# Diagonal and bias terms of two graph convolutions: from GpSimd and VectorE additions to TensorE products

## Chip, cores and metric

One core of a Trainium2 chip (trn2). The metric is device microseconds of one execution; lower is better. A profiled execution also gives a span, from its first to its last instruction.

## What is computed

All node features are fp32, 4096 x 128; `adj` is 4096 x 4096.

```python
h = relu(layernorm(x));  x = x + (adj.T @ h) / adj.sum(0)[:, None]          # message
h = relu(layernorm(x));  x = x + relu(S1 @ h @ W1)                          # convolution 1
h = relu(layernorm(x));  x = x + relu(S2 @ (h @ W2.T + b))                  # convolution 2
h = relu(layernorm(x))                                                      # then three rounds of
v = mlp_uv(adj @ u);  u = mlp_vu(adj @ v)                                   # two 3-layer MLPs
```

`S1` and `S2` are `d[:, None] * (adj + I) * d[None, :]` with `d` the inverse root of the row sums. The identity inside both is what the change is about, and the bias `b` of convolution 2.

## The kernel before

**Tiling.** A pass over `adj` is cut into four superchunks (`s` = 0 to 3) of 1024 output columns, each of 32 pieces (`k`) of 128 x 1024. Pass 0 is the message. Passes 1 and 2 are the convolutions, passes 3 and up the MLP stage. Four of the 32 pieces (`KEPT` = 7, 15, 23, 31) stay in SBUF from pass 1 on; the other 28 are streamed by SyncE into a ring of seven slots in every pass.

**A piece.** From pass 1 on, ScalarE rounds a piece to fp32r (`hi`, line 406), VectorE takes the rest (`lo`, line 610), and TensorE does six products of 512 columns into two PSUM banks: two of `h_lo` with `hi` (line 858), two of `h_hi` with `hi` (line 861), two of `h_hi` with `lo` (line 871). `hi` and `lo` have four buffers each; both engines wait for `pieces_used`, which TensorE raises with its last product of a piece. SyncE refills a ring slot when `lo_ready` says that VectorE has read it.

**The tail.** What is left of superchunk `s` (products with the small weights, transposes, layer norm) is spread over the pieces of superchunk `s + 1`, each step at a piece index in the tables `tails`, one of two halves `h` after the other. So the tails of convolution 1 run in superchunks 1 to 3 of pass 1 and 0 of pass 2; those of convolution 2 in superchunks 1 to 3 of pass 2 and 0 of pass 3. In a convolution tail TensorE does `weigh` (line 887) or `turn` (line 880), `turn_norm` (line 894) and `second_weight` (line 901) or `first_uv_weight` (line 908), four products or transposes of 128 columns each for a half; an fp32 product is two instructions in the trace, a transpose one.

**The identity.** For a streamed piece `k` that crosses the diagonal of superchunk `s` (`diagonal(s)`, seven in each), GpSimd adds the identity to the 128 x 128 block in the ring (`add_identity`, line 801) when the load has landed, and ScalarE waits for `diag_added` in place of the load. GpSimd's order is written out by hand: the additions stand between its `inv_root` steps (line 759), which give the layer norm its inverse roots. For the kept pieces, which are read in later passes too, TensorE adds two products against the rounded identity `ident_r` (line 867), `h_lo` and `h_hi`, ahead of its wait for `lo`.

**The bias.** After `second_weight` VectorE adds `b`, which is held on all partitions, from PSUM into `cols` (`add_bias`, line 674). ScalarE then scales it (`scale_hw`, line 429).

**Order.** Each engine's program is built by `whole_program`, which names the superchunks in order; a pass in `unrolled` is written out, another is a loop over its middle superchunks. Here ScalarE and TensorE have passes 0, 1 and 2 written out.

Of the kernel before, what the change touches and what calls it, by code (L numbers as in the profile page):

```python
# [5 lines left out]
F32 = mybir.dt.float32  # L6
F32R = mybir.dt.float32r
# [5 lines left out]
P = 128  # L13
# [31 lines left out]
def build(nc, x, adj, adj_t, w_l1, w_l2t, b_l2, mlp_w, mlp_b, out):  # L45
    with ExitStack() as ctx:
        def sb(name, shape, dt=F32):
            return ctx.enter_context(nc.sbuf_tensor(name, shape, dt))

        def sem(name):  # L50
            return ctx.enter_context(nc.semaphore(name))
# [16 lines left out]
        wl2 = sb("wl2", [P, P])  # L68
        bl2 = sb("bl2", [P, P])
        mw = sb("mw", [P, 6, P])  # L70
        mb = sb("mb", [P, 6])
        ident = sb("ident", [P, P])
        ident_r = sb("ident_r", [P, P], F32R)
        stats = sb("stats", [P, 2, TH, 6])
        mean_var = sb("mean_var", [P, 2, TH, 2])
# [40 lines left out]
        w_landed = sem("w_landed")  # L116
        diag_added = sem("diag_added")
        bias_added = sems("bias_added", 2)
        ident_zeroed = sem("ident_zeroed")
# [146 lines left out]

        def diagonal(s):

            return [k for k in range(s * 2 * TH, (s + 1) * 2 * TH) if k not in KEPT]

        def diagonal_count(p, k):

            return (p - 1) * (KT - len(KEPT)) + STREAMED.index(k) + 1

        def load_x(eng, j):
# [63 lines left out]
        def _(eng):  # L339
            eng.wait_ge(ident_made, 1)  # L340
            eng.activation(ident_r[:, :], ident[:, :], ACT.Copy).then_inc(consts_rounded, 1)
            load_x(eng, 1)
            load_x(eng, 2)
# [39 lines left out]
            def superchunk(G, p, s, steps):  # L383
                def sum_rows(k):
                    n = G * PER + k
                    eng.wait_ge(ring_landed[n % RING], 16 * (n // RING + 1))
                    if n >= HI:
                        eng.wait_ge(row_summed, n - HI + 1)
                    eng.activation(hi[:, k % HI, :], ring[:, n % RING, :], ACT.Copy,  # L389
                                   accum_out=row_part[:, k, s:s + 1]).then_inc(row_summed, 1)  # L390

                def bulk(k):
                    n = G * PER + k
                    if p in (1, 2) and k in diagonal(s):

                        eng.wait_ge(diag_added, diagonal_count(p, k))
                    elif k not in KEPT:
                        eng.wait_ge(ring_landed[ring_slot(k)], 16 * ring_count(G, k))
                    elif p == 1:
                        eng.wait_ge(kept_landed[s * len(KEPT) + KEPT.index(k)], 16)  # L400

                    if isinstance(G, int) and n < FIRST + HI:
                        eng.wait_ge(row_summed, n - HI + 1)
                    else:
                        eng.wait_ge(pieces_used, n - HI + 1)
                    eng.activation(hi[:, k % HI, :], piece_source(k, s, G), ACT.Copy).then_inc(hi_ready, 1)  # L406
                run(sum_rows if p == 0 else bulk, steps)
# [13 lines left out]
            def scale_hw(end):  # L421
                def step(h, G, s):

                    eng.wait_ge(bias_added[h], G - SC + 1)
                    t0 = tile0(G, s, h)
                    for q in range(TH):
                        to = rows[:, h, q, :] if end else \
                            h_next[:, bass.ds(t0 + q, 1), :].rearrange("p a f -> p (a f)")
                        op = eng.activation(to, cols[:, h, q, :], ACT.Copy, scale=d_inv2[:, bass.ds(t0 + q, 1)])
                    op.then_inc(conv_next_ready[h], 1)  # L430
                return step
# [84 lines left out]
            def weights_here():  # L516
                eng.wait_ge(w_landed, 16 * WEIGHT_LOADS)

            whole_program(eng, superchunk, tails, refill, weights_here, lambda: None, unrolled=(0, 1, 2))


        @block.vector
        def _(eng):
            eng.memset(h0[:, :, P:P + 1], 1.0).then_inc(consts_made, 1)
            eng.memset(minus_half[:, :], -0.5).then_inc(consts_made, 1)

# [143 lines left out]

            def add_bias(h, G, s):

                eng.wait_ge(hw_done[h], G - SC + 1)
                eng.tensor_tensor(cols[:, h, :, :], tail(h).rearrange("p (q f) -> p q f", q=TH),
                                  bl2[:, :].unsqueeze(1).to_broadcast([P, TH, P]), ALU.add)\
                   .then_inc(bias_added[h], 1)

            def stats_after(h, G, s):
# [42 lines left out]

            def conv(*more):
                return lambda G, s: slots([(7, 15, add_conv), (8, 16, stats_after), (9, 17, aggr_after),
                                           (11, 20, norm_after(True)), *more], G, s)

            def conv_end(*more):
                return lambda G, s: slots([(7, 13, add_conv), (8, 14, stats_after), (9, 15, aggr_after),
                                           (11, 17, norm_after(True)), *more], G, s)

# [3 lines left out]
                    message(True, (18, 25, end_lo))(G, s), {1: [lambda: weigh_degrees(HALVES - 1)]}),  # L733
                "conv1": conv((17, 26, add_bias)), "conv1_end": conv_end((17, 23, add_bias), (20, 26, end_lo)),
                "conv2": conv(), "conv2_end": conv_end((20, 26, tail_lo)),
                "uv": mlp(), "uv_end": mlp((21, 23, tail_lo)),
# [4 lines left out]
            refill["message"] = refilled_message  # L741
            def weights_here():
                eng.wait_ge(w_landed, 16 * WEIGHT_LOADS)

            whole_program(eng, superchunk, tails, refill, weights_here, lambda: None)


        @block.gpsimd
        def _(eng):
# [3 lines left out]
                              base=0, pattern=[[-1, P]], channel_multiplier=1).then_inc(ident_made, 1)  # L753
            eng.wait_ge(consts_made, 2)

# [14 lines left out]
            eng.dma_start(wl2[:, :], w_l2t).then_inc(w_landed, 16)  # L770
            eng.dma_start(bl2[:, :], b_l2.partition_broadcast(P)).then_inc(w_landed, 16)
            for i in range(6):
# [23 lines left out]

            def add_identity(p, k):

                eng.wait_ge(ring_landed[ring_slot(k)], 16 * ring_count(p * SC + k // (2 * TH), k))
                own = ring[:, ring_slot(k), (k % (2 * TH)) * P:(k % (2 * TH) + 1) * P]  # L800
                eng.tensor_tensor(own, own, ident[:, :], ALU.add).then_inc(diag_added, 1)  # L801

            for p in (1, 2):
                for s in range(SC):
                    G = p * SC + s - 1

                    first = {0: len(diagonal(s)), 1: TH}.get(s, 0)
                    second = 0 if s == SC - 1 else len(diagonal(s))
                    for k in diagonal(s)[:first]:
                        add_identity(p, k)  # L810
                    inv_root(0, norm_turn(G), rstd[:, 0, :])
                    for k in diagonal(s)[first:second]:
                        add_identity(p, k)
                    inv_root(1, norm_turn(G), rstd[:, 1, :])
                    for k in diagonal(s)[max(first, second):]:
                        add_identity(p, k)
            for h in range(2):
                inv_root(h, norm_turn(3 * SC - 1), rstd[:, h, :])


        @block.tensor
        def _(eng):
            eng.wait_ge(consts_rounded, 1)

            def superchunk(G, p, s, steps):
# [17 lines left out]
                def bulk(k):  # L843
# [16 lines left out]
                    for h in range(2):  # L860
                        eng.matmul(acc(s % 2, h), a[:, k, :], hi[:, k % HI, h * BANK:(h + 1) * BANK],  # L861
                                   start=False, stop=False)
                    if p in (1, 2) and k in KEPT and k // (2 * TH) == s:

                        c = (k % TH) * P
                        for w in (b, a):
                            eng.matmul(acc(s % 2, k // TH % 2, c, c + P), w[:, k, :], ident_r[:, :],
                                       start=False, stop=False)
# [28 lines left out]
            def second_weight(h, G, s):  # L897

                eng.wait_ge(norm_t_copied[h], G - SC + 1)
                for q in range(TH):  # L900
                    op = eng.matmul(tail(h, q), cols[:, h, q, :], wl2[:, :], start=True, stop=True)
                op.then_inc(hw_done[h], 1)
# [48 lines left out]
            def weights_here():  # L951
                eng.wait_ge(w_landed, 16 * WEIGHT_LOADS)

            nothing = dict.fromkeys(("message", "conv1", "conv2", "uv", "vu"), lambda base: {})
# [27 lines left out]
```

## Time and profile before

| | us |
|---|---|
| median of 3 runs | 1628.31 |
| lowest, highest | 1627.49, 1630.55 |
| the profiled execution, its own time | 1627.49 |
| its span | 1625.7 |
| TensorE busy | 1601.0 |
| VectorE busy | 1290.2 |
| ScalarE busy | 1247.6 |
| GpSimd busy | 127.2 |

The granted TensorE clock was 1.000 over the span. PE is TensorE's products, PEld its weight loads, DVE VectorE, ACT ScalarE, POOL GpSimd. The ends of products are modelled and overlap, so prices of products are read from start to start. A busy time is an average over stages; the convolution passes lie between 238 and 679 us.

### The profile page before, as it was taken

The page shows a single profiled execution, that of the slowest core. Times are in us where ns is not written, and L with a number is a line of the kernel's source. Part 1 is how long each engine was busy: PE and PEld are TensorE (multiplying, and loading weights), DVE is VectorE, ACT ScalarE, POOL GpSimd, SP SyncE. Part 2 cuts the span into 40 slices and gives each one's busy share as a digit, 9 for nine tenths or more (in the row PEclk, how much of TensorE's full clock was granted, in tenths as well). Part 3 has the DMA queues.
Part 4 walks back from the last instruction along what each step waited for, and adds up shares of the span by engine and source line. Part 5 has one row for each costly group of instructions (what it writes and reads, how often), then busy time and mean ns, then how long its engine had stood idle before and what let it go on. Part 6 is the DMA issues. An engine that isn't in the chain of part 4 may idle for free.

```text
span 1625.7 us, 26690 instructions
## 1 busy us (share of the span) xinstructions
PE 1601.0 (98%) x8176; PEld 1331.3 (82%) x8176; DVE 1290.2 (79%) x1650; ACT 1247.6 (77%) x1528; POOL 127.2 (8%) x117
## 2 busy tenths in 40 slices
PE   7999999999999999999999999999999999999998
PEld 7999996888788887877778877778877788877786
DVE  4202139999999999988988889888898888988896
ACT  6766777778787787877887778777787777877775
POOL 2200131120402303000000000000000000000000
PEclk9999999999999999999999999999999999999999
DMA  9998989888888898888888888888888888889994
GB/s 319 354 324 320 323 319 357 309 312 292 279 299 308 302 311 303 313 293 295 310 307 304 295 294 297 308 284 302 289 295 313 297 309 301 295 293 306 320 328 147
DMA packets 142670, 492.76 MB, mean 303 GB/s; under 512 B 15441, under 2 KB 23633, under 8 KB 142561
## 3 DMA queue, kind: packets, MB, share of 16 engines
q1 hardware_dynamic: 134160, 486.86, 86.3%
q10 hardware_dynamic: 7920, 3.93, 0.8%
q8 instruction: 58, 0.95, 0.2%
q0 software_dynamic: 480, 0.59, 0.1%
q14 instruction: 52, 0.42, 0.1%
HBM read 489.23 MB, written 2.10 MB: 302 GB/s over the span
## 4 chain that ended last, share of the span: by engine, by line
PE 73%; DVE 5%; issue 2%; ACT 2%; POOL 1%; DMA 1%; DVEq 0%; ACTq 0%; SPq 0%
PE ps L871 22%; PE ps L858 22%; PE ps L861 22%; PE ps L914 4%; DVE lo L610 3%; PE ps L930 2%; DMA ring<-in_adj_t 1%; ACT hi L406 1%; POOL ring L801 1%; DVE stats L530 1%; DVE rows L553 0%; PE ps L908 0%; PE ps L887 0%; PE ps L894 0%; POOL rstd L759 0%
## 5 line engine op out<-in xcount | busy, mean ns | idle before, releaser
L610 DVE TENSOR_TENSOR lo<-ring,hi 128x1024 fp32r<-128x1024 f32 x784 | 945.0, 1226 | 123.0 <-ACT hi L406 91.0
L406 ACT ACTIVATE hi<-ring 128x1024 fp32r<-128x1024 f32 x784 | 825.0, 1059 | 251.9 <-PE ps L871 222.8
L858 PE MATMUL ps<-hi,h_lo 128*128 128x512 f32 x1792 | 592.9, 412 | 2.8 <-ACT hi L406 2.8
L871 PE MATMUL ps<-lo,h_hi 128*128 128x512 f32 x1792 | 556.7, 392 | 6.2 <-DVE lo L610 5.6
L861 PE MATMUL ps<-hi,h_hi 128*128 128x512 f32 x1792 | 553.4, 390 | 0.0
L858 PEld LDWEIGHTS ps<-hi,h_lo 128*128 128x128 f32 x1792 | 330.1, 188 | 98.6 <-issue 39.8
L871 PEld LDWEIGHTS ps<-lo,h_hi 128*128 128x128 f32 x1792 | 332.8, 188 | 86.6 <-DVE lo L610 18.0
L861 PEld LDWEIGHTS ps<-hi,h_hi 128*128 128x128 f32 x1792 | 336.3, 188 | 73.0
L839 PE MATMUL ps<-kept,ring 128*128 128x129 f32 x2048 | 231.8, 277 | 8.4 <-ACT kept L354 8.4
L839 PEld LDWEIGHTS ps<-kept,ring 128*128 128x128 f32 x2048 | 231.6, 194 | 8.3 <-issue 8.3
L389 ACT ACTIVATE hi<-ring 128x1024 fp32r<-128x1024 f32 x128 | 134.9, 1054 | 67.3 <-DMA ring<-in_adj 63.4
L610 DVE TENSOR_TENSOR lo<-kept,hi 128x1024 fp32r<-128x1024 f32 x112 | 137.1, 1224 | 20.2 <-PE ps L871 9.9
L406 ACT ACTIVATE hi<-kept 128x1024 fp32r<-128x1024 f32 (+1 forms) x112 | 118.8, 1060 | 29.5 <-PE ps L871 28.3
L704 DVE SCALAR_TENSOR_TENSOR rows<-cols 128x512 f32<-128x512 f32 x120 | 82.1, 685 | 6.3 <-ACT cols L475 6.3
L475 ACT ACTIVATE cols<-ps,mb 128x512 f32<-128x512 f32 (+1 forms) x120 | 80.5, 672 | 7.1 <-PE ps L871 4.3
L914 PE MATMUL ps<-rows,mw 128*128 128x512 f32 x160 | 81.4, 592 | 2.1 <-DVE rows L704 2.1
L759 POOL TENSOR_TENSOR rstd<-var_eps,minus_half 128x4 f32<-128x4 f32 x32 | 46.1, 1440 | 378.0 <-DVE var_eps L547 378.0
L801 POOL TENSOR_TENSOR ring<-ring,ident 128x128 f32<-128x128 f32 x56 | 59.3, 1074 | 75.4 <-DMA ring<-in_adj_t 75.1
L617 DVE RECIPROCAL inv_raw<-ps 128x4 f32<-128x4 f32 x8 | 1.4, 177 | 70.6 <-PE ps L839 70.6
L643 DVE TENSOR_REDUCE row_sum<-row_part 128x4 f32<-128x16 f32 x8 | 1.4, 169 | 62.0 <-ACT hi L389 62.0
L561 DVE SCALAR_TENSOR_TENSOR h_lo<-h_next,h_hi 128x512 fp32r<-128x512 f32 x42 | 29.0, 690 | 15.6 <-ACT h_hi L347 15.6
L914 PEld LDWEIGHTS ps<-rows,mw 128*128 128x128 f32 x160 | 29.8, 188 | 10.4 <-DVE rows L704 4.3
(71 smaller groups left out, 463.8 us busy)
## 6 DMA issues: line engine op xcount, KB each, us to landing
ring<-in_adj_t SPq DMA_DIRECT2D x784, 512.0 KB, 5.2
ring<-in_adj SPq DMA_DIRECT2D x128, 512.0 KB, 5.7
kept<-in_adj_t SPq DMA_DIRECT2D x16, 512.0 KB, 7.0
out<-xs ACTq DMA_DIRECT2D x8, 256.0 KB, 4.8
xs<-in_x ACTq DMA_DIRECT2D x7, 256.0 KB, 8.0
xs<-in_x SPq DMA_DIRECT2D x1, 256.0 KB, 3.0
mw<-in_L_gnn_uv_W POOLq DMA_DIRECT2D x3, 64.0 KB, 5.6
mw<-in_L_gnn_vu_W POOLq DMA_DIRECT2D x3, 64.0 KB, 5.4
```

The source lines that it names most:

```text
L389: eng.activation(hi[:, k % HI, :], ring[:, n % RING, :], ACT.Copy, accum_out=row_part[:, k, s:s + 1]).then_inc(row_summed, 1)
L406: eng.activation(hi[:, k % HI, :], piece_source(k, s, G), ACT.Copy).then_inc(hi_ready, 1)
L475: op = eng.activation(cols[:, h, :, :].rearrange("p q f -> p (q f)"), acc(s % 2, h) if i == 0 else tail(h), ACT.Identity, bias=mb[:, b:b + 1])
L610: eng.tensor_tensor(lo[:, k % LO, :], piece_source(k, s, G), hi[:, k % HI, :].bitcast(F32), ALU.subtract).then_inc(lo_ready, 1)
L704: eng.scalar_tensor_tensor(out=rows[:, h, :, :], in0=v, scalar=SLOPE, in1=v, op0=ALU.mult, op1=ALU.max).then_inc(act_ready[i][h], 1)
L759: eng.tensor_tensor(to, var_eps[:, h, :], minus_half[:, 0:TH], ALU.pow)\
L801: eng.tensor_tensor(own, own, ident[:, :], ALU.add).then_inc(diag_added, 1)
L839: op = eng.matmul(nodes(s % 2, j), ring[:, n % RING, j * P:(j + 1) * P], h0[:, k, :], start=k == 0 and j % 2 == 0, stop=k == KT - 1, skip_ ...
L858: eng.matmul(acc(s % 2, h), b[:, k, :], hi[:, k % HI, h * BANK:(h + 1) * BANK], start=first, stop=False)
L861: eng.matmul(acc(s % 2, h), a[:, k, :], hi[:, k % HI, h * BANK:(h + 1) * BANK], start=False, stop=False)
L871: op = eng.matmul(acc(s % 2, h), a[:, k, :], lo[:, k % LO, h * BANK:(h + 1) * BANK], start=False, stop=last)
L914: eng.matmul(tail(h), mw[:, 3 * kind + i, :], rows[:, h, :, :].rearrange("p q f -> p (q f)"), start=True, stop=True).then_inc(lin_done[i - ...
```

## The change

The identity's additions leave GpSimd, `diagonal` and its counts go, and TensorE does the two products against `ident_r` for all 32 diagonal pieces of passes 1 and 2. `add_bias` leaves VectorE: the bias is loaded as one row, split into a rounded and a rest part (`bl2_hi` by ScalarE, `bl2_lo` by VectorE, once), and TensorE adds both to each group of 128 columns with a product of one contraction row against a row of ones. ScalarE scales straight from PSUM. GpSimd's `inv_root` steps become a loop, and ScalarE's pass 2 is no longer written out.

```diff
@@ scalar
             eng.activation(ident_r[:, :], ident[:, :], ACT.Copy).then_inc(consts_rounded, 1)
+            eng.wait_ge(consts_made, 2)
+            eng.activation(ones_r[:, :], ones_f[:, :], ACT.Copy).then_inc(consts_rounded, 1)
...
-                    if p in (1, 2) and k in diagonal(s):
-
-                        eng.wait_ge(diag_added, diagonal_count(p, k))
-                    elif k not in KEPT:
+                    if k not in KEPT:
                         eng.wait_ge(ring_landed[ring_slot(k)], 16 * ring_count(G, k))
...
-                    eng.wait_ge(bias_added[h], G - SC + 1)
+                    eng.wait_ge(hw_done[h], G - SC + 1)
...
-                        op = eng.activation(to, cols[:, h, q, :], ACT.Copy, scale=d_inv2[:, bass.ds(t0 + q, 1)])
+                        op = eng.activation(to, tail(h, q), ACT.Identity, scale=d_inv2[:, bass.ds(t0 + q, 1)])
...
             def weights_here():
                 eng.wait_ge(w_landed, 16 * WEIGHT_LOADS)
-
-            whole_program(eng, superchunk, tails, refill, weights_here, lambda: None, unrolled=(0, 1, 2))
+                eng.activation(bl2_hi[:, :], bl2[:, :], ACT.Copy).then_inc(bias_split, 1)
+
+            whole_program(eng, superchunk, tails, refill, weights_here, lambda: None, unrolled=(0, 1))
@@ vector
             eng.memset(h0[:, :, P:P + 1], 1.0).then_inc(consts_made, 1)
+            eng.memset(ones_f[:, :], 1.0).then_inc(consts_made, 1)
...
-            def add_bias(h, G, s):
-
-                eng.wait_ge(hw_done[h], G - SC + 1)
-                eng.tensor_tensor(cols[:, h, :, :], tail(h).rearrange("p (q f) -> p q f", q=TH),
-                                  bl2[:, :].unsqueeze(1).to_broadcast([P, TH, P]), ALU.add)\
-                   .then_inc(bias_added[h], 1)
...
-                "conv1": conv((17, 26, add_bias)), "conv1_end": conv_end((17, 23, add_bias), (20, 26, end_lo)),
-                "conv2": conv(), "conv2_end": conv_end((20, 26, tail_lo)),
+                "conv1": conv, "conv1_end": conv_end(end_lo),
+                "conv2": conv, "conv2_end": conv_end(tail_lo),
...
+            def split_bias():
+                eng.wait_ge(bias_split, 1)
+                eng.tensor_tensor(bl2_lo[:, :], bl2[:, :], bl2_hi[:, :].bitcast(F32), ALU.subtract)\
+                   .then_inc(bias_split, 1)
@@ gpsimd
-            eng.wait_ge(consts_made, 2)
+            eng.wait_ge(consts_made, 3)
...
-            eng.dma_start(bl2[:, :], b_l2.partition_broadcast(P)).then_inc(w_landed, 16)
+            eng.dma_start(bl2[:, :], b_l2.rearrange("(a f) -> a f", a=1)).then_inc(w_landed, 16)
...
-            def add_identity(p, k):
-
-                eng.wait_ge(ring_landed[ring_slot(k)], 16 * ring_count(p * SC + k // (2 * TH), k))
-                own = ring[:, ring_slot(k), (k % (2 * TH)) * P:(k % (2 * TH) + 1) * P]
-                eng.tensor_tensor(own, own, ident[:, :], ALU.add).then_inc(diag_added, 1)
...
+            with eng.Fori(SC - 1, 3 * SC) as G:
+                for h in range(2):
+                    inv_root(h, norm_turn(G), rstd[:, h, :])
@@ tensor
-            eng.wait_ge(consts_rounded, 1)
+            eng.wait_ge(consts_rounded, 2)
...
-                    if p in (1, 2) and k in KEPT and k // (2 * TH) == s:
+                    if p in (1, 2) and k // (2 * TH) == s:
...
-                    op = eng.matmul(tail(h, q), cols[:, h, q, :], wl2[:, :], start=True, stop=True)
+                    eng.matmul(tail(h, q), cols[:, h, q, :], wl2[:, :], start=True, stop=False)
+                    eng.matmul(tail(h, q), ones_r[0:1, :], bl2_hi[:, :], start=False, stop=False)
+                    op = eng.matmul(tail(h, q), ones_r[0:1, :], bl2_lo[:, :], start=False, stop=True)
                 op.then_inc(hw_done[h], 1)
...
             def weights_here():
                 eng.wait_ge(w_landed, 16 * WEIGHT_LOADS)
+                eng.wait_ge(bias_split, 2)
```

## Rows read from the trace of the kernel before

**Rows 1.** The page, parts 1 and 4: TensorE busy, and the chain that ended last by line.

```profile
PE 1601.0 (98%) x8176; PEld 1331.3 (82%) x8176; DVE 1290.2 (79%) x1650; ACT 1247.6 (77%) x1528; POOL 127.2 (8%) x117
...
PE ps L871 22%; PE ps L858 22%; PE ps L861 22%; PE ps L914 4%; DVE lo L610 3%; PE ps L930 2%; DMA ring<-in_adj_t 1%; ACT hi L406 1%; POOL ring L801 1%; DVE stats L530 1%; DVE rows L553 0%; PE ps L908 0%; PE ps L887 0%; PE ps L894 0%; POOL rstd L759 0%
```

**Rows 2.** Busy time by stretch; columns as the heading row, us and counts.

```profile
core 0: us, PE busy (x) PEld busy (x) DVE busy (x) ACT busy (x) POOL busy (x), PEclk, DMA share, GB/s
238.00:285.96 47.96, 45.33 (x198) 34.21 (x197) 45.81 (x78) 35.99 (x43) 7.34 (x7) 1.00 0.96 350
285.96:484.78 198.82, 196.34 (x938) 161.16 (x937) 187.89 (x265) 159.66 (x217) 44.38 (x36) 1.00 0.87 297
484.78:678.91 194.13, 192.37 (x903) 156.95 (x902) 182.34 (x258) 154.71 (x190) 38.50 (x29) 1.00 0.88 305
678.91:874.75 195.84, 195.84 (x865) 157.33 (x864) 171.22 (x161) 155.27 (x166) 0.00 (x0) 1.00 0.87 302
```

**Rows 3.** TensorE in order of time at a diagonal pair: start, duration, what.

```profile
632.28 0.62 PE L858 MATMUL ps<-hi,h_lo 128*128 128x512 f32 x2
...
634.54 0.22 PE L867 MATMUL ps<-ident_r,h_lo 128*128 128x128 f32 x1
634.60 0.28 PE L867 MATMUL ps<-ident_r,h_hi 128*128 128x128 f32 x1
634.72 0.68 PE L871 MATMUL ps<-lo,h_hi 128*128 128x512 f32 x2
635.23 0.63 PE L858 MATMUL ps<-hi,h_lo 128*128 128x512 f32 x2
```

**Rows 4.** TensorE in order of time at two tail groups.

```profile
293.86 1.05 PE L887 MATMUL ps<-wl,cols 128*128 128x128 f32 x8
294.67 0.71 PE L858 MATMUL ps<-hi,h_lo 128*128 128x512 f32 x2
295.21 0.62 PE L861 MATMUL ps<-hi,h_hi 128*128 128x512 f32 x2
...
492.68 0.60 PE L880 MATMUL ps<-ident,cols 128*128 128x128 f32 x4
493.04 0.71 PE L858 MATMUL ps<-hi,h_lo 128*128 128x512 f32 x2
493.59 0.63 PE L861 MATMUL ps<-hi,h_hi 128*128 128x512 f32 x2
```

**Rows 5.** Waits from 286 to 679 us: total us, times, longest us.

```profile
ACT hi L406 <- POOL ring L801: 20.6, 6, 4.0
DVE lo L610 <- ACT hi L406: 11.1, 20, 1.4
PEld ps L871 <- DVE lo L610: 11.0, 25, 1.2
```

**Rows 6.** Groups by line and shape: busy us, mean ns, idle before and its releaser.

```profile
L801 POOL TENSOR_TENSOR ring<-ring,ident 128x128 f32<-128x128 f32 x56 | 59.3, 1074 | 75.4 <-DMA ring<-in_adj_t 75.1
...
L463 ACT ACTIVATE cols<-ps,deg_pow 128x128 f32<-128x128 f32 x32 | 9.0, 361 | 0.0
...
L429 ACT ACTIVATE h_next<-cols,d_inv 128x128 f32<-128x128 f32 x24 | 7.7, 390 | 7.9 <-DVE cols L674 7.9
...
L674 DVE TENSOR_TENSOR cols<-ps,bl 128x512 f32<-128x512 f32 x8 | 5.5, 686 | 0.9 <-PE ps L901 0.9
...
L867 PE MATMUL ps<-ident_r,h_lo 128*128 128x128 f32 x8 | 1.8, 223 | 0.0
```

**Rows 7.** All engines in order of time where pass 1 begins.

```profile
229.81 10.32 PE L839 MATMUL ps<-kept,ring 128*128 128x129 f32 x91
...
237.55 3.90 ACT L406 ACTIVATE hi<-ring 128x1024 fp32r<-128x1024 f32 x4 [2.76 <-issue]
...
250.20 1.06 ACT L406 ACTIVATE hi<-ring 128x1024 fp32r<-128x1024 f32 x1 [1.21 <-DMA ring<-in_adj_t]
...
256.02 0.73 PE L871 MATMUL ps<-lo,h_hi 128*128 128x512 f32 x2 [0.40 <-DVE lo L610]
```

More of the change, by code:

```diff
@@ L68, in build @@
         wl2 = sb("wl2", [P, P])
-        bl2 = sb("bl2", [P, P])
+        bl2 = sb("bl2", [1, P])
+        bl2_hi = sb("bl2_hi", [1, P], F32R)
+        bl2_lo = sb("bl2_lo", [1, P], F32R)
         mw = sb("mw", [P, 6, P])
@@ L73, in build @@
         ident_r = sb("ident_r", [P, P], F32R)
+        ones_r = sb("ones_r", [P, P], F32R)
+        ones_f = sb("ones_f", [P, P])
         stats = sb("stats", [P, 2, TH, 6])
@@ L116, in build @@
         w_landed = sem("w_landed")
-        diag_added = sem("diag_added")
-        bias_added = sems("bias_added", 2)
+        bias_split = sem("bias_split")
         ident_zeroed = sem("ident_zeroed")
@@ L265, in ring_count @@
             return (G - SC) * (len(STREAMED) // RING) + (FIRST + STREAMED.index(k)) // RING + 1
[L267 to L273, printed above, removed]
         def load_x(eng, j):
@@ L720, in message, with conv, conv_end @@
                                            (11, 17, aggr_after), (13, 20, norm_after(direct)), *more], G, s)
[L722 to L726, printed above, removed]
+            def conv(G, s):
+                return slots([(7, 15, add_conv), (8, 16, stats_after), (9, 17, aggr_after),
+                              (11, 20, norm_after(True))], G, s)
+            def conv_end(lo):
                 return lambda G, s: slots([(7, 13, add_conv), (8, 14, stats_after), (9, 15, aggr_after),
-                                           (11, 17, norm_after(True)), *more], G, s)
+                                           (11, 17, norm_after(True)), (20, 26, lo)], G, s)
             tails = {
@@ L741, in _ @@
             refill["message"] = refilled_message
-            def weights_here():
-                eng.wait_ge(w_landed, 16 * WEIGHT_LOADS)
-            whole_program(eng, superchunk, tails, refill, weights_here, lambda: None)
+            def split_bias():
+                eng.wait_ge(bias_split, 1)
+                eng.tensor_tensor(bl2_lo[:, :], bl2[:, :], bl2_hi[:, :].bitcast(F32), ALU.subtract)\
+                   .then_inc(bias_split, 1)
+            whole_program(eng, superchunk, tails, refill, split_bias, lambda: None)
         @block.gpsimd
@@ L795, in _ @@
                 inv_root_degrees(j)
-            def add_identity(p, k):
-                eng.wait_ge(ring_landed[ring_slot(k)], 16 * ring_count(p * SC + k // (2 * TH), k))
-                own = ring[:, ring_slot(k), (k % (2 * TH)) * P:(k % (2 * TH) + 1) * P]
-                eng.tensor_tensor(own, own, ident[:, :], ALU.add).then_inc(diag_added, 1)
[L803 to L818, printed above, removed]
+            with eng.Fori(SC - 1, 3 * SC) as G:
+                for h in range(2):
+                    inv_root(h, norm_turn(G), rstd[:, h, :])
         @block.tensor
         def _(eng):
-            eng.wait_ge(consts_rounded, 1)
+            eng.wait_ge(consts_rounded, 2)
             def superchunk(G, p, s, steps):
```

## Prediction

> **What bounds the kernel now.** I read the page first. TensorE is busy 98% of the span and the chain that ended last is mostly its three bulk lines, 858, 861 and 871 [rows 1]; the reader is to see that nothing else comes near it over the whole program. The change touches only the two convolution passes, so the second view is busy time by stretch [rows 2]. The cuts are starts of every 32nd copy of line 406 (ScalarE's rounded piece), so a stretch is one superchunk or several: the first is superchunk 0 of pass 1, the second the four superchunks in which the tails of the first convolution run, the third the four of the second, the fourth four of the MLP stage. In the second and third TensorE is busy 196.34 of 198.82 us and 192.37 of 194.13 us, and VectorE 187.89 and 182.34 us: both engines are nearly full. In the MLP stage TensorE has no gap at all (195.84 of 195.84) and VectorE has much room (171.22). So in the convolution passes TensorE is the bound, with VectorE some 5% behind it, and a wait on one piece shows up in TensorE now and then.
>
> The third view is TensorE in order of time, for prices [rows 3, 4]. From 632.28 to 634.54 us ten products of 512 columns start: 0.226 us each, so a piece of six takes 1.36 us. I use starts because the modelled ends overlap. Four full fp32 products of a tail (eight instructions) hold the queue from 293.86 to 294.67 us, and the two products after them take 0.54 us in place of 0.45, so 0.90 us in all; four transposes take 0.36 us and the same 0.09, so 0.45.
>
> With that I work out what TensorE needs from 285.96 to 678.91 us (the second and third stretch, 392.95 us [rows 2]): 8 superchunks of 32 pieces of six products, 1536 x 0.226 = 347.1; 24 groups of four products, 21.6; 24 groups of four transposes, 10.8; 7 pairs of diagonal products at 0.24 (below), 1.7. Sum 381.2 us. The other 11.7 us are stalls; that is all that can be won in these two stretches.
>
> The fourth view is the waits there [rows 5]: ScalarE waited 20.6 us for GpSimd's diagonal add, VectorE 11.1 us for ScalarE and the weight load of line 871 11.0 us for VectorE's low part. That is the chain the change cuts, damped at each step by the four buffers of hi and lo.
>
> **The change, part by part.**
>
> *Diagonal off GpSimd.* The 56 adds of line 801, 59.3 us of GpSimd [rows 6], go, and with them ScalarE's wait for them. GpSimd isn't in the chain otherwise.
>
> *Diagonal onto TensorE.* Each pass now has 32 pairs of 128-column products against the rounded identity, where it had 4: 56 pairs more. The pair exists in the trace: starts at 634.54 and 634.60, line 871 at 634.72, line 858 at 635.23 [rows 3]. From 634.54 to 635.23 is 0.69 us, less two ordinary products (0.45) leaves 0.24 us a pair. It is more than two times the 0.06 between the pair's starts, which I read as weight loads that no long product covers.
>
> Seven of the 56 lie in superchunk 0 of pass 1, on pieces 0 to 6. There TensorE is busy with the first pass until about 240.1 us, ScalarE's first piece came at 237.55, and piece 8 waits for a DMA until 250.20 us [rows 7]; after it TensorE waits for VectorE again and again (256.02, and 2.6 us idle over the stretch [rows 2, 7]). Those loads queue for slots that TensorE frees at the end of the first pass, not for GpSimd. So I cost these seven at nothing: the work that hides them is the VectorE-bound stretch behind piece 8. Without that cover they cost 7 x 0.24 = 1.7 us. For the same reason the 2.76 us that ScalarE waited ahead of its first piece is worth nothing: TensorE wasn't free. The other 49 pairs lie where TensorE is the bound: 49 x 0.24 = 11.8 us.
>
> *Bias onto TensorE.* The eight additions of line 674 (5.5 us of VectorE) go; line 901 gets two products of one contraction row for each of its 32 groups of 128 columns, so 64 products. No row shows a product of one row. Bounds: 0.058 us each if only columns count (the pair's 0.06), 3.7 us in all; 0.112 if they are paced like the tail's own instructions (0.90 / 8), 7.2 us. I take 0.112, since they stand among exactly those instructions and each brings a weight load of its own, as every product does (8176 of each [rows 1]).
>
> By the Trainium skill, "TensorEngine Tiling (Array Packing)", section Key Properties, changing the tiling mode drains TensorE; a product of one row could be put in a smaller row tile than its neighbours. By that rule the sum grows to 1649.5, worked out from rows under the rivals.
>
> *ScalarE's scaling* now reads PSUM and waits for the product itself: line 429 took 390 ns from SBUF and line 463, scaling from PSUM, 361 ns [rows 6]. No cost, and the 7.9 us for which line 429 waited for VectorE's addition go; ScalarE has 39 us in 198.82 free, so that wins nothing of itself.
>
> *Set-up.* One memset, one rounding of the ones and the split of the bias: the rounding is in ScalarE's idle time at the start, the split between ScalarE's last sum and TensorE's end of the first pass, covered by the 10.32 us of line 839 that run to 240.1 [rows 7]; without cover about 1.2 us together (an estimate: four small operations, none longer than the 0.36 us of line 463's [rows 6]). The wait on the split stands in front of TensorE's first piece and ends about 5 us before TensorE gets there.
>
> *Loops.* ScalarE's second convolution pass becomes a loop like the one it runs in the MLP stage. There TensorE shows no gap and ScalarE is busy 155.27 of 195.84 us [rows 2], so nothing: the free 40 us cover it. Were that room gone, the loop's own instructions would show; no row prices them, and the MLP stretch bounds them at the gaps it has, none.
>
> *What comes back.* VectorE loses 5.5 us in the second stretch while TensorE's work grows by 28 pairs and the bias, some 14 us: VectorE's 187.89 becomes about 182.4 of some 208. In the third, 21 pairs (5 us) are added to 194.13, VectorE stays at 182.34. Both move towards the MLP stage's ratio (171.22 of 195.84), where TensorE doesn't stall. So most of the 11.7 us go; what should stay is the last superchunk of each pass, where VectorE also splits the next operand, and transposes that wait for the normalisation. I take 8 of 11.7.
>
> Sum: + 11.8 + 7.2 - 8 = +11.0 us on the profiled execution's 1627.49: 1638.5. That execution is the fastest of the three runs, 0.8 us below the median, so for a median I say 1639 us. Lowest by these bounds: 11.8 + 3.7 - 11.7 = +3.8, 1632. Highest: 11.8 + 1.7 + 7.2 = +20.7, 1649.
>
> **The rivals.**
>
> *Drains.* If each switch between a full product and one of one row drains the array: a 128-column product of line 867 takes 223 ns to its end [rows 6] while the next may start after 0.06, so up to 0.163 a switch, two for each of 32 groups: 10.4 us more, 1649.5. For it: these are the only products of one row, so no row speaks of them. Against it: mixed lines (867 among 861 and 871) show no such cost [rows 3], but all of them are of 128 rows. The Trainium skill's sentence above bears on this; no run here shows it.
>
> *The stalls stay.* If they came from VectorE alone and not from GpSimd, few come back: up to 1649 as above. Against: the 20.6 us of waits for GpSimd, and VectorE's new room.
>
> *TensorE's additions fit into its gaps.* If a small product costs only its columns, 0.058, then 162 products (98 + 64) cost 9.4 us against 11.7 us of stalls that go: -2.3, 1626; and if the 2.76 us ahead of the first piece count too, 1623, which is faster. It decides below 11.7 / 162 = 0.072 us a product. For it: starts 0.06 apart within a pair. Against: the measured whole of the pair, 0.24 us.
>
> **How the numbers follow.** TensorE-bound as summed: 0.63; drains: 0.19; stalls stay: 0.05; additions fit: 0.13, of which 0.08 within 0.2% (3.3 us, about what a measurement here can tell from no change) and 0.05 below it. So faster 0.05, same 0.08, slower 0.87. The range runs from the lowest bound, 1632, to the drains, 1650.
>
> **What would show it.** Stretches with first-convolution tails near 52 us for each superchunk (49.7 before), second ones near 49 (48.5), superchunk 0 unchanged near 48; a start-to-start cost of 0.24 for each pair; eight fp32 instructions and eight of the bias in about 1.8 us; ScalarE's wait for line 801 gone and the waits of line 871 on VectorE under 4 us. Wrong would be: bias groups of 2.5 us and more (drains), stalls as many as before, or gains in superchunk 0.

## The result and the profile after

The changed kernel takes 1652.89 us (median of 4 runs, 1651.38 to 1654.79) where the kernel before took 1627.90: ratio 1.0155, 95% interval 1.0144 to 1.0168, 25.0 us slower. The forecast was 1639 us in 1632 to 1650: slower, as said, but by more than twice as much, and outside the range.

Busy time by stretch of the changed kernel, cut at the same pieces as [rows 2] (columns as there):

```profile
235.35:285.50 50.15, 48.58 (x236) 38.87 (x236) 45.81 (x83) 36.79 (x43) 5.53 (x3) 1.00 0.93 349
285.50:506.83 221.33, 221.33 (x1057) 182.70 (x1056) 182.40 (x258) 163.92 (x216) 15.95 (x8) 0.98 0.81 271
506.83:703.20 196.37, 195.81 (x945) 162.49 (x944) 180.60 (x257) 156.88 (x190) 15.95 (x8) 1.00 0.87 298
```
Superchunk 0 of pass 1 still ends at 285.5 us (285.96 before). The second stretch, with the tails of the first convolution, has grown from 198.82 to 221.33 us; the third from 194.13 to 196.37; the MLP stretch behind it (703.20 to 899.04, again 195.84 us) has not moved. The spans of the two profiles differ by 26.3 us (1652.0 and 1625.7); 22.5 of them lie in the four superchunks that carry the bias, and some 2 us where the round loop turns, near 1100 us (the last experiment). TensorE is now busy in every microsecond of the second stretch, with VectorE at 182.40: the profile shows no gap there, and TensorE has more to do. The granted clock is 0.98 in it, which [rows 2] never showed.

The waits of the two convolution stretches (286 to 703 us):

```profile
ACT hi L400 <- PE ps L843: 81.6, 214, 1.7
DVE lo L606 <- ACT hi L400: 42.2, 56, 4.2
...
PEld ps L843 <- DVE lo L606: 2.1, 5, 0.8
```
ScalarE's wait for GpSimd (20.6 us in [rows 5]) is gone, and the weight load of line 843 (871 before) waits 2.1 us for VectorE in place of 11.0. The chain of stalls is gone, as intended; whether the change cut it or a busier TensorE covers it is taken up under the second experiment. VectorE now waits for ScalarE far longer (42.2 us against 11.1), and ScalarE for TensorE's last product of a piece (81.6 us, line 843; 46.9 before, line 871): TensorE, behind both, is slower to hand back buffers. ScalarE waits 10.9 us for the last bias product (line 875), as it had waited for VectorE's addition.

A diagonal pair, and then a bias group of the first convolution, TensorE in order of time:

```profile
302.70 0.63 PE L830 MATMUL ps<-hi,h_lo 128*128 128x512 f32 x2
...
303.63 0.22 PE L839 MATMUL ps<-ident_r,h_lo 128*128 128x128 f32 x1
...
304.31 0.63 PE L830 MATMUL ps<-hi,h_lo 128*128 128x512 f32 x2
```
```profile
331.19 0.38 PE L873 MATMUL ps<-wl,cols 128*128 128x128 f32 x2
331.50 0.32 PE L874 MATMUL ps<-bl_hi,ones_r 1*128 1x128 f32 x1
331.66 0.27 PE L875 MATMUL ps<-bl_lo,ones_r 1*128 1x128 f32 x1
331.86 0.49 PE L873 MATMUL ps<-wl,cols 128*128 128x128 f32 x2
...
334.20 0.73 PE L830 MATMUL ps<-hi,h_lo 128*128 128x512 f32 x2
334.77 0.62 PE L833 MATMUL ps<-hi,h_hi 128*128 128x512 f32 x2
```
The piece with a pair lasts from 302.70 to 304.31, 1.61 us, against 1.36 for one without: 0.25 us a pair. The bias group holds the queue from 331.19 to 334.20, 3.01 us, and the products behind it take 0.57 us in place of 0.45: 3.1 us, where the four products alone took 0.90 in [rows 4]. One group of 128 columns, line 873 to line 873, takes 0.78 us on average (331.86 to 334.20 is three of them). So the eight products of one row cost 2.2 us, 0.28 us each, not 0.112. "1*128" beside lines 874 and 875 is the part of the array in use. A group of 2.5 us and more was the prediction's own sign of being wrong, by the drains.

Behind two of the eight groups the clock falls. Busy time and granted clock (the number after POOL's) around 482 and 496 us, and TensorE in order of time at the first of the two:

```profile
478.00:482.00 4.00, 4.00 (x22) 3.07 (x20) 4.00 (x8) 2.03 (x2) 1.53 (x1) 1.00 0.59 186
482.00:485.60 3.60, 3.60 (x10) 2.80 (x10) 1.10 (x1) 1.75 (x5) 0.00 (x0) 0.53 0.85 289
...
495.70:499.20 3.50, 3.50 (x10) 2.74 (x9) 0.01 (x1) 2.04 (x6) 0.00 (x0) 0.51 0.77 281
```
```profile
482.03 1.16 PE L830 MATMUL ps<-hi,h_lo 128*128 128x512 f32 x2
482.99 1.05 PE L833 MATMUL ps<-hi,h_hi 128*128 128x512 f32 x2
483.84 1.05 PE L843 MATMUL ps<-lo,h_hi 128*128 128x512 f32 x2
```
In both stretches the clock granted is about half, the 1.2 GHz level, for some 3.5 us; the profile shows no gap of TensorE ahead of them (4.00 of 4.00 us busy), and what it did was a bias group. Two products of 512 columns take 0.85 us there (482.99 to 483.84), in place of 0.45. No product waited for data, so in the chain this looks like plain TensorE work. In all 23 recorded runs of the changed kernel the mean granted clock over the span is 0.996 or 0.997; in the runs of the kernel before it is mostly 0.998 or more (0.997 to 1.000). So the profile with its falls is no exception.

Put together for the second stretch, with the prices above: 192.6 us of TensorE's work as it was (by the prediction's prices 768 products of 512 columns, 16 groups of four products, 8 of four transposes and 4 pairs; the other 6.2 of the 198.82 us were stalls), 28 pairs 7.0, eight bias groups 17.7, the two falls of the clock some 3 (priced below): 220 of the 221.33 us.

### The profile page after: what moved, and what is told of

It is laid out like the page before. It is cut to its first block, busy times and chain, and to the rows that moved or that the text cites. A ratio compares the mean times of both kernels' runs of the same rounds, so it can differ in the third digit from the quotient of the medians.

```text
span 1652.0 us, 27065 instructions
## 1 busy us (share of the span) xinstructions
PE 1631.6 (99%) x8352; PEld 1361.5 (82%) x8352; DVE 1282.5 (78%) x1644; ACT 1254.6 (76%) x1530; POOL 71.9 (4%) x61
## 4 chain that ended last, share of the span: by engine, by line
PE 96%; DVE 2%; DMA 1%; issue 1%; ACT 1%; POOL 0%; ACTq 0%; DVEq 0%; POOLq 0%
PE ps L843 24%; PE ps L830 24%; PE ps L833 24%; PE ps L811 14%; PE ps L888 4%; PE ps L904 2%; DMA ring<-in_adj_t 1%; DVE lo L606 1%; PE ps L873 1%; PE ps L839 1%; PE ps L874 0%; PE ps L859 0%; PE ps L882 0%; PE ps L866 0%; ACT hi L400 0%
## 5 line engine op out<-in xcount | busy, mean ns | idle before, releaser
L750 POOL TENSOR_TENSOR rstd<-var_eps,minus_half 128x4 f32<-128x4 f32 x32 | 49.9, 1561 | 534.2 <-DVE var_eps L543 534.2
L888 PEld LDWEIGHTS ps<-rows,mw 128*128 128x128 f32 x160 | 29.8, 188 | 10.4 <-DVE rows L693 4.3
L904 PEld LDWEIGHTS ps<-mw,rows 128*128 128x128 f32 x256 | 33.5, 191 | 2.5
```

The lines of the kernel that those rows point to most:

```text
L750: eng.tensor_tensor(to, var_eps[:, h, :], minus_half[:, 0:TH], ALU.pow)\
L888: eng.matmul(tail(h), mw[:, 3 * kind + i, :], rows[:, h, :, :].rearrange("p q f -> p (q f)"), start=True, stop=True).then_inc(lin_done[i - ...
L904: op = eng.matmul(tail(h, q), rows[:, h, q, :], mw[:, 3 * kind, :], start=True, stop=True)
```

## The experiments

**Only the diagonal moves** (bias back on VectorE):

```diff
-                    eng.matmul(tail(h, q), cols[:, h, q, :], wl2[:, :], start=True, stop=False)
-                    eng.matmul(tail(h, q), ones_r[0:1, :], bl2_hi[:, :], start=False, stop=False)
-                    op = eng.matmul(tail(h, q), ones_r[0:1, :], bl2_lo[:, :], start=False, stop=True)
+                    op = eng.matmul(tail(h, q), cols[:, h, q, :], wl2[:, :], start=True, stop=True)
...
+                "conv1": conv((17, 26, add_bias)), "conv1_end": conv_end((17, 23, add_bias), (20, 26, end_lo)),
```

> Only the diagonal moves to TensorE; the bias stays VectorE's addition (line and wait as before). Theory A (the bias groups carry the miss): 49 pairs at 0.24 us cost 11.8 us, some 8 of the 11.7 us of stalls come back, so 1631 to 1633 us, and the granted clock stays at 1.000. Theory B (the pairs carry the miss): 1642 us or more.

1634.41 us, ratio 1.0049 (1.0032 to 1.0065), 7 us slower.

```profile
285.53:487.33 201.80, 200.95 (x993) 168.46 (x992) 185.65 (x266) 162.67 (x216) 12.95 (x8) 1.00 0.86 295
487.33:683.95 196.62, 196.02 (x945) 162.36 (x944) 180.67 (x257) 156.94 (x190) 15.00 (x8) 1.00 0.87 300
```
The two stretches take 201.80 and 196.62 us, 3.0 and 2.5 more than before, which is theory A's size; the clock stays at 1.00 in both. The total is 1.4 us above the range of the expectation, of which about 1 us lies behind the turn of the round loop (the last experiment). The pairs do not carry the miss.

**Only the bias moves** (diagonal back on GpSimd, `add_identity` as before):

```diff
-                    if p in (1, 2) and k // (2 * TH) == s:
+                    if p in (1, 2) and k in KEPT and k // (2 * TH) == s:
```

> Only the bias moves to TensorE; the diagonal stays with GpSimd. Theory A: eight groups of 3.0 us in place of 0.9, 17 us, with a little back from VectorE's 5.5 us, so 1643 to 1648 us, more if the granted clock falls behind a group again. Theory B: 7 us, 1635 us.

1648.91 us, ratio 1.0130 (1.0113 to 1.0147), 21.5 us slower. Theory A, a little above its range; and four stretches at the lower clock, each behind a bias group. The first of them, and the whole second stretch:

```profile
317.30:320.80 3.50, 3.50 (x9) 2.72 (x9) 2.53 (x3) 1.88 (x5) 2.05 (x1) 0.51 0.79 245
285.98:503.85 217.87, 217.87 (x1002) 178.65 (x1001) 186.28 (x258) 162.40 (x216) 45.07 (x36) 0.97 0.81 274
```
The bias alone brings the falls of the clock, and how many there are differs between kernels with the same groups (two in the changed kernel, four here).

The second line holds something more. 192.6 us of old work, 17.7 for the bias and four falls at 1.6 us (priced below) make 216.6, so of the 6.2 us of stalls only about 1.3 are left in this stretch, though GpSimd's additions are all still there. So stalls also go when TensorE has more to do, without the additions being taken away.

**All 128 contraction rows** (the bias in row 0 of 128, the other rows zero):

```diff
-                    eng.matmul(tail(h, q), ones_r[0:1, :], bl2_hi[:, :], start=False, stop=False)
-                    op = eng.matmul(tail(h, q), ones_r[0:1, :], bl2_lo[:, :], start=False, stop=True)
+                    eng.matmul(tail(h, q), ones_r[0:BR, :], bl2_hi[:, :], start=False, stop=False)
+                    op = eng.matmul(tail(h, q), ones_r[0:BR, :], bl2_lo[:, :], start=False, stop=True)
```

> The changed kernel, but the ones and the split bias fill all 128 contraction rows (the bias in row 0, zeros below), so all products have 128 rows; counts, columns and order as they were. Theory A1 (the change of rows makes the array drain): a group falls from 3.0 to 1.8 us, 8 x 1.2 = 10 us less, and 3 to 5 us more if the clock stays up: 1638 to 1643 us. Theory A2 (the mixing of fp32 and fp32r products costs, whatever their rows): groups stay at 3.0 us, 1650 us and more.

1639.07 us, ratio 1.0076 (1.0059 to 1.0093): 13.8 us faster than the changed kernel, with the same products, columns and order.

```profile
329.26 0.38 PE L877 MATMUL ps<-wl,cols 128*128 128x128 f32 x2
329.40 0.30 PE L878 MATMUL ps<-bl_hi,ones_r 128*128 128x128 f32 x1
329.54 0.28 PE L879 MATMUL ps<-bl_lo,ones_r 128*128 128x128 f32 x1
329.65 0.44 PE L877 MATMUL ps<-wl,cols 128*128 128x128 f32 x2
...
330.99 0.68 PE L834 MATMUL ps<-hi,h_lo 128*128 128x512 f32 x2
```
```profile
284.92:492.35 207.43, 207.43 (x1057) 175.79 (x1056) 182.10 (x258) 163.66 (x216) 15.95 (x8) 1.00 0.85 288
```
The group lasts from 329.26 to 330.99, 1.73 us in place of 3.01. The second stretch is 207.43 us, 13.9 less than in the changed kernel, and its clock is 1.00. Theory A2 falls: fp32 and fp32r alternate here exactly as before. A1 holds so far; that a product of one row costs by itself (A3, below) is still open. The change of rows costs (3.01 - 1.73) / 8 = 0.16 us each time, two times for each of 32 groups of columns; the 0.163 of the prediction's rival, read from line 867's 223 ns [rows 6], was its size.

**One wide product for a half**:

```diff
+                eng.matmul(tail(h), ones_r[0:1, :], bl2_hi[:, :], start=True, stop=False, skip_group_check=True)
+                eng.matmul(tail(h), ones_r[0:1, :], bl2_lo[:, :], start=False, stop=False, skip_group_check=True)
                 for q in range(TH):
-                    eng.matmul(tail(h, q), cols[:, h, q, :], wl2[:, :], start=True, stop=False)
...
+                    op = eng.matmul(tail(h, q), cols[:, h, q, :], wl2[:, :], start=False, stop=q == TH - 1, skip_group_check=True)
```

> The changed kernel, but the bias is added for a whole half at once: two products of one row and 512 columns stand ahead of the four full products, so a group has two changes of rows in place of eight. Theory A1 and A2 both: 0.9 + 0.45 + two changes at about 0.2 us, 1.8 us a group, 1638 to 1643 us. If each product of one row cost its 0.28 us over the pace wherever it stands (theory A3), 1.9 us a group too, but with the extra on the two wide products and not on the full products behind them.

1639.13 us, ratio 1.0069 (1.0052 to 1.0085).

```profile
328.76 0.61 PE L844 MATMUL ps<-lo,h_hi 128*128 128x512 f32 x2
329.31 0.50 PE L873 MATMUL ps<-bl_hi,ones_r 1*128 1x512 f32 x1
329.65 0.39 PE L874 MATMUL ps<-bl_lo,ones_r 1*128 1x512 f32 x1
329.97 1.16 PE L876 MATMUL ps<-wl,cols 128*128 128x128 f32 x8
330.88 0.71 PE L831 MATMUL ps<-hi,h_lo 128*128 128x512 f32 x2
```
By the pace of line 844 the first wide product should start at 329.21; it starts at 329.31. The next two starts are 0.34 and 0.32 us on, in place of 0.226, and the four full products take 0.91 in place of 0.81. So each of the four steps around the two wide products is about 0.1 us late, 0.4 us for one change of rows there and one back. That the group came to the expected time doesn't tell A1 from A3; the weight loads in the same trace do:

```profile
329.31 0.18 PEld L873 LDWEIGHTS ps<-bl_hi,ones_r 1*128 1x128 f32 x1 [0.35 <-issue]
329.41 0.18 PEld L874 LDWEIGHTS ps<-bl_lo,ones_r 1*128 1x128 f32 x1
329.97 0.30 PEld L876 LDWEIGHTS ps<-wl,cols 128*128 128x128 f32 x2 [0.37 <-issue]
```
At both changes of rows the load starts only when its product does (329.31 and 329.97). The load of line 874, with one row like the one before it, starts 0.24 us ahead of its product (329.41 and 329.65). In the changed kernel likewise: the loads at the two changes start with their products (331.50 and 331.86), and from line 874 to line 875, with no change between, is 0.16 us against 0.14 with 128 rows. So the delay goes with the change, not with each product of one row, and A3 falls.

**Neither**: the diagonal-only kernel without the added pairs, so that the identity of the streamed pieces is left out of both convolutions.

```diff
-                    if p in (1, 2) and k // (2 * TH) == s:
+                    if p in (1, 2) and k in KEPT and k // (2 * TH) == s:
```

> The kernel with only the diagonal moved (the first of these experiments), with the 56 added pairs left out: the identity of the streamed diagonal pieces is in no sum here, neither from GpSimd nor from TensorE; the bias stays on VectorE. It prices the pairs by themselves (difference to that experiment) and what GpSimd's additions cost the kernel before (difference to it). If the stalls come from GpSimd: 8 us below the kernel before, 1619 us, and the pairs then cost 15 us. If they come from VectorE's own load: 2 to 5 us below, 1622 to 1625 us, and the pairs cost 9 to 12 us, 0.2 us each for the 49 that aren't hidden.

1622.00 us, ratio 0.9965 (0.9953 to 0.9978), 5.9 us below the kernel before.

```profile
285.50:480.52 195.02, 194.18 (x937) 162.18 (x936) 184.56 (x266) 161.66 (x216) 12.96 (x8) 1.00 0.88 305
480.52:672.02 191.50, 190.89 (x903) 157.68 (x902) 179.79 (x257) 156.77 (x190) 15.02 (x8) 1.00 0.89 309
```
So GpSimd's additions cost the kernel before 5.9 us (3.6 to 7.6 by the interval, and together with the loops that GpSimd and ScalarE run here), by 3.8 us in the second stretch (198.82 to 195.02) and 2.6 in the third (194.13 to 191.50). That is the edge of the second expectation: half of the 11.7 us of stalls go with GpSimd's additions, and half remain without them. The 56 pairs cost 1634.41 - 1622.00 = 12.4 us, 0.25 for each of the 49 outside superchunk 0, which is the pair's price in the trace; the two stretches alone (201.80 - 195.02 and 196.62 - 191.50) give 11.9 us, 0.24 each. What GpSimd's additions did to cost that much is in the kernel before, by line 801 (duration in ns: least, median, longest):

```profile
L801 POOL TENSOR_TENSOR ring<-ring,ident x56: 450/596/6358, 237.0 to 626.4; 128x128 f32<-128x128 f32 x56
```
The same 128 x 128 addition takes between 0.45 us and 6.36. The Trainium skill, "GPSIMD Engine Reference", section Key points, says that GpSimd shares its SBUF interfaces with VectorE, with contention when VectorE has two inputs in SBUF, which line 610 has; no run here takes line 610 away, so that link is argued, not shown.

**32 contraction rows** in place of one:

```diff
-        BR = 128
+        BR = 32
```

> The changed kernel with the ones and the split bias on 32 contraction rows (the bias in row 0, zeros below). If what costs is a row tile other than the whole array's, a group takes 3.0 us as with one row; if only the single row costs, 1.7 us as with 128 rows.

1650.26 us (one run).

```profile
331.39 0.38 PE L877 MATMUL ps<-wl,cols 128*128 128x128 f32 x2
331.70 0.32 PE L878 MATMUL ps<-bl_hi,ones_r 32*128 32x128 f32 x1
...
334.41 0.73 PE L834 MATMUL ps<-hi,h_lo 128*128 128x512 f32 x2
```
The group lasts from 331.39 to 334.41, 3.02 us, as with one row. So it isn't the single row: going to a part of the array ("32*128") other than the whole, and back, costs as much. The Trainium skill's sentence that a change of tiling mode drains TensorE ("TensorEngine Tiling (Array Packing)", Key Properties) agrees with these groups, at 0.16 us a change; what the profile shows of it is the weight load that does not start ahead.

This run also prices the clock, as it fell in none of its bias groups. Superchunk 0 of pass 2 in this kernel, and then in the changed one, where it fell twice:

```profile
448.59:503.88 55.29, 55.29 (x271) 45.78 (x270) 45.37 (x65) 41.08 (x55) 3.89 (x2) 1.00 0.75 253
```
```profile
448.40:506.83 58.43, 58.43 (x271) 48.07 (x270) 45.56 (x65) 41.28 (x54) 3.90 (x2) 0.94 0.72 241
```
The same 271 products take 55.29 us at a clock of 1.00 and 58.43 at 0.94: 3.1 us for two falls.

**Wide and 128 rows**:

```diff
-                eng.matmul(tail(h), ones_r[0:1, :], bl2_hi[:, :], start=True, stop=False, skip_group_check=True)
+                eng.matmul(tail(h), ones_r[:, :], bl2_hi[:, :], start=True, stop=False, skip_group_check=True)
```

> The changed kernel with the bias as two products of 512 columns and 128 contraction rows for a half, ahead of the four full products: no change of rows at all, and two weight loads for the bias in place of eight. Group 0.9 + 0.45 = 1.35 us; 8 x 0.4 us below the kernel with 128 rows and with the wide product of one row: 1635 to 1637 us. If each change of rows costs nothing by itself and the number of products decides, the same as the wide product of one row, 1639 us.

1636.55 us, ratio 1.0056 (1.0039 to 1.0073).

```profile
329.88 0.39 PE L876 MATMUL ps<-bl_hi,ones_r 128*128 128x512 f32 x1
330.12 0.39 PE L877 MATMUL ps<-bl_lo,ones_r 128*128 128x512 f32 x1
330.34 1.05 PE L879 MATMUL ps<-wl,cols 128*128 128x128 f32 x8
331.15 0.71 PE L834 MATMUL ps<-hi,h_lo 128*128 128x512 f32 x2
```
Starts are 0.24 and 0.22 us apart and the four products take 0.81, as in [rows 4]: with no change of rows no product is late, and the load of line 876 starts at 329.65, 0.23 us ahead of its product. From 329.88 to 331.15 is 1.27 us, against 1.67 in the wide kernel of one row (from 329.21), 0.4 us for two changes, 3.2 us for eight groups; the runs differ by 2.6. This run alone would not tell A1 from A3, as it has no product of one row either; the weight loads above do. This is the fastest form of the whole change, and still 8.7 us behind the kernel before. No form tried here beats that; the kernel without the identity is 5.9 us ahead of the kernel before, which is about what a diagonal at no cost would give.

**The kernel before, once more**:

> The kernel before, unchanged, for a second profile: whether the granted clock falls behind the turn of the round loop, near 1070 us, in it too (it did in every profile with the changed parts and not in the one profile of before). If the fall there comes with the phase, 1 to 2 us in some profiles; if it needs the change, the clock stays at 1.000 over the span.

1627.54 us (one run).

```profile
1070.00:1077.20 7.20, 4.36 (x19) 3.03 (x18) 1.67 (x2) 2.85 (x3) 0.00 (x0) 1.00 0.40 146
1077.20:1080.70 3.50, 3.50 (x10) 2.73 (x9) 3.50 (x4) 3.00 (x5) 0.00 (x0) 0.51 0.75 227
```
The clock falls here too, behind a pause of TensorE (4.36 of 7.20 us busy) where the round loop turns. So that fall belongs to no change: the first profile of before happened not to have it. The two superchunks around the turn (1019.78 to 1122.74 us) take 102.96 us here and 101.04 in the first profile (1021.63 to 1122.67); it moves a single profile by 1 to 2 us, and may explain some of the 1.4 us by which the expectation of the first experiment missed. The two profiles of this one kernel also differ ahead of that: superchunk 0 of pass 1 ends at 284.09 us here and at 285.96 there.

## Why the prediction missed

**The step that failed** is the bias's price: "I take 0.112, since they stand among exactly those instructions". It is the term of the sum that was mis-sized, 7.2 us for 64 products. Measured, a product of one row costs 0.28 us, 17.7 us in all. The 0.112 itself is right for what it was read from: with 128 rows the group takes 1.73 us, the "about 1.8 us" of the forecast. What the sum put at nothing is the change of rows, 0.16 us for each of 64, which the rows of before, all of 128 rows, could not show.

**The rival that held** is the drains, given 0.19. Its condition (each change of rows costs), its count and its price (0.163 a change from line 867's duration, 10.4 us) were borne out, and it said 1649.5. That the array drains at a change is the rule's wording; the runs show the cost and the late weight load. The trace of before spoke neither for nor against this rival, and I let rows weigh against it that were all of 128 rows. The statement that did bear on it was the Trainium skill's ("TensorEngine Tiling (Array Packing)", Key Properties), and the change contained 64 such switches.

**What no case had** is the clock. Behind some bias groups it falls to the lower level for some 3.5 us, 1.6 us lost each time, about 3 us in the changed kernel. With it the rival's 1649.5 becomes about 1652.5, against the 1652.89 measured, and the range's end of 1650 is passed; the 32-row kernel, with the same groups and no fall behind them, took 1650.26 (one run). Why it falls behind some groups and not behind others with the same instructions stays open; the runs show it behind groups of narrow products of one row (twice in the changed kernel, four times in the bias-only one) and behind the loop's pause, and in the convolution stretches of no other kernel here.

**The pairs**: 0.24 forecast, 0.25 in the trace and by two kernels' difference; that uncovered weight loads are the reason was not tested. **Seven hidden in superchunk 0**: nothing speaks against it, but it is not shown. The end moved from 285.96 to 285.50 us, and it is 285.53 with the pairs alone and 285.50 without any added pair; the two profiles of the kernel before are 1.87 us apart there, more than the 1.7 us in question. **ScalarE's 2.76 us worth nothing**: likewise; its first piece came at 235.35 in place of 237.55, and the superchunk ended 0.46 us earlier. **What comes back**: 8 forecast. The second stretch had 6.2 us of stalls and has about 1, the third had 5.5 and has 2.5, so some 8 came back. Its reason is shown in part only: without GpSimd's additions, and with nothing in their place, 5.9 us go; the 128-row kernel is 4.7 us behind the diagonal-only one (1639.07 to 1634.41) where its bias products cost 7.2, so some 2.5 more came back with the bias. But with the bias alone the second stretch already lost some 5 of its 6.2, with GpSimd's additions in place. So the two parts don't add up to shares, and how much of the 8 us is owed to the additions that left and how much to a longer TensorE stays open. **Scaling, set-up, loops**: no stretch shows them.

With the change of rows taken out, the sum's own 1639 is what was measured (1639.07); with pairs at 12.4 and bias at 7.2 its costs stand too, and the 8.4 that came back is what is left over between them and the result, so that term has its size by subtraction.

## What to carry to other kernels

A product whose contraction rows differ from its neighbours' costs twice here, on the way in and on the way out, some 0.16 us each with 128 columns and 0.2 with 512: pad a bias row with zeros to the full height, or gather such products so that there are two changes and not eight. When the trace lacks an operation, a price read from its neighbours can leave out what only the new neighbourhood brings; the absence of a cost in rows that cannot show it says nothing. On an engine that is 98% busy, work taken over from an engine that is 8% busy is paid in full: 12.4 us of products replaced additions that had cost 5.9 us of waiting.

## What was not expected of the hardware

The granted clock can fall with TensorE shown busy without a gap: 4.00 of 4.00 us busy ahead of 482 us, and then 0.53 of full clock over 3.6 us; the work ahead was products of one contraction row between full ones. Busy is by modelled ends there: the sixteen instructions of 128 columns of a group were spread over 3 us (331.19 to 334.20), with weight loads that start late. It fell behind six of the sixteen groups of this kind in two kernels, and behind none of the groups of 128 rows. And one and the same GpSimd addition of 128 x 128 took between 0.45 and 6.36 us beside a VectorE that was busy for 187.89 of 198.82 us.
